# Statistics of x groups 1 and 2 issued behind the scaling of layer 0's queries

**Profile.** The page is one execution under the profiler, slowest core; times in us unless marked ns, Lnnn a source line. Parts: engine busy times, 40 slices in busy tenths (PEclk is TensorE's granted clock), DMA queues, the critical chain, the costliest instruction groups (busy, mean ns, idle before and its releaser), DMA issues.

```text
span 126.6 us, 3480 instructions; the slowest of 8 cores (122.2 to 126.6 us)
## 1 busy us (share of the span) xinstructions
PE 107.9 (85%) x1062; PEld 89.3 (71%) x1062; DVE 113.7 (90%) x330; ACT 92.3 (73%) x215; POOL 55.1 (44%) x42
## 2 busy tenths in 40 slices
PE   0143898999999999997994699899999999999990
PEld 0122362577999989896884589699998778668990
DVE  0888999997999999999979994899999999999962
ACT  2210949999999999999699957899997493455200
POOL 5047155198264320000004993069399999130000
PEclk9999999999999999999999559999999999999999
DMA  4689989999783029999403002000000000000002
GB/s 86 157 228 340 318 253 322 318 311 337 211 289 96 5 73 256 258 209 294 164 4 85 0 5 83 0 3 0 8 0 0 5 0 0 5 0 0 5 0 83
DMA packets 10965, 15.22 MB, mean 120 GB/s; under 512 B 579, under 2 KB 8900, under 8 KB 9924
## 3 DMA queue, kind: packets, MB, share of 16 engines
q1 hardware_dynamic: 10512, 14.62, 39.7%
q10 hardware_dynamic: 436, 0.39, 0.9%
HBM read 14.75 MB, written 0.26 MB: 119 GB/s over the span
## 4 chain that ended last, share of the span: by engine, by line
PE 64%; DMA 11%; SPq 8%; ACT 5%; issue 5%; DVE 4%; DVEq 0%; ACTq 0%
PE O L450 14%; PE S L407 9%; PE S L417 7%; PE S L418 7%; PE S L419 7%; DMA y_T<-yT 6%; SPq L304 6%; PE O L455 6%; PE O L459 5%; PE O L457 5%; DMA rows<-x_keys 5%; ACT wts L585 2%; ACT wts L599 2%; PE T L344 2%; DVE wts L798 1%
## 5 line engine op out<-in xcount | busy, mean ns | idle before, releaser
L798 DVE TENSOR_TENSOR wts<-adj,wts 128x1024 f32<-128x1024 f32 x32 | 39.0, 1218 | 1.4 <-ACT wts L599 1.1
L455 PE MATMUL O<-vals,wts 128*128 128x129 f16 x176 | 32.0, 226 | 1.9 <-DVE wts_lo L805 1.9
L989 POOL TENSOR_TENSOR key_scale<-sq_len,neg_half 128x4 f32<-128x4 f32 x8 | 28.0, 3507 | 9.7 <-DVE sq_len L775 9.7
L459 PE MATMUL O<-vals,wts_lo 128*128 128x129 f16 x176 | 32.1, 225 | 0.0
L592 ACT ACTIVATE wts<-S,key_scale 128x256 f32<-128x256 f32 (+1 forms) x52 | 23.3, 537 | 12.1 <-PE O L459 5.5
L457 PE MATMUL O<-vals,wts 128*128 128x128 f16 x176 | 32.0, 223 | 0.0
L417 PE MATMUL S<-q_T,keys 128*128 128x256 f16 (+1 forms) x92 | 26.8, 292 | 0.2
L419 PE MATMUL S<-q_T,keys 128*128 128x256 f16 (+1 forms) x92 | 26.8, 291 | 0.0
L418 PE MATMUL S<-q_T,keys 128*128 128x256 f16 (+1 forms) x92 | 26.8, 291 | 0.0
L805 DVE TENSOR_TENSOR wts_lo<-wts 128x1024 f16<-128x1024 f32 x22 | 26.5, 1218 | 0.2
L585 ACT ACTIVATE wts<-S,key_scale 128x256 f32<-128x256 f32 (+1 forms) x52 | 24.3, 604 | 0.0
(11 more groups left out here) (85 smaller groups left out, 149.7 us busy)
## 6 DMA issues: line engine op xcount, KB each, us to landing
adj<-adjT SPq DMA_DIRECT2D x8, 1024.0 KB, 12.7
y_T<-yT SPq DMA_DIRECT2D x8, 256.0 KB, 6.5
rows<-y_keys SPq DMA_DIRECT2D x8, 256.0 KB, 8.8
rows<-x_keys SPq DMA_DIRECT2D x7, 256.0 KB, 5.7
out<-x_res ACTq DMA_DIRECT2D x2, 128.0 KB, 1.8
x_res<-x_own SPq DMA_DIRECT2D x1, 128.0 KB, 2.3
x_res<-x_own ACTq DMA_DIRECT2D x1, 128.0 KB, 2.5
w_T<-WT SPq DMA_DIRECT2D x1, 64.0 KB, 5.3
```

The lines of the kernel that those rows point to most:

```text
L455: nc.tensor.matmul(o, hi[:, c], v[:, 0, 0:D + 1], start=first and j == 0 and u % HALF == 0, stop=False, skip_group_check=True)
L459: last = nc.tensor.matmul(o, lo[:, c], v[:, 0, 0:D + 1], start=False, stop=final and j == n - 1, skip_group_check=True)
L798: nc.vector.tensor_tensor(w, adj[:, t0:t0 + n, u0 * P:(u0 + un) * P], w, ALU.mult).then_inc(wts_ready, 1)
L989: nc.gpsimd.tensor_tensor(out_, in_, neg_half[:, 0:in_.shape[1]], ALU.pow).then_inc(ready, 1)
```

**Timings so far.**

- time, median of 3 runs: 127.82 us (126.66 to 128.78)
- profiled execution, span of the slowest core: 126.6 us (cores 122.2 to 126.6)
- PE (TensorE) busy: 107.9 us, 85%
- DVE (VectorE) busy: 113.7 us, 90%
- ACT (ScalarE) busy: 92.3 us, 73%
- POOL (GpSimd) busy: 55.1 us, 44%
- chain that ended last: PE 64%, DMA 11%, SPq 8%, ACT 5%, issue 5%, DVE 4%

**Reference program.**

```python
h = jnp.maximum(_layernorm(x, axis=-1), 0.0)
x = x + _L0_gnn_ref(h, adj, W, bias, b)     # layer 0
h = jnp.maximum(_layernorm(x, axis=-1), 0.0)
x = x + _L1_gnn_ref(h, y, adj)              # layer 1
# layer 0: A = h @ h.T / (|h| |h|.T) * b;  A = exp(tanh(A / 8) * 8) * adj
#          A = A / sum(A);  (A @ h) @ W.T + bias
# layer 1: softmax over the neighbours of cos(h, y);  0.5 * (P @ y) + 0.5 * h
```

**Modification.** On VectorE, `stats_x`, `mean_x` and `var_x` of groups 1 and 2 get beat -66; they had beats -70 to -67. `make_q0` and `take_rows` stay at beat -67, `var_x` of group 0 at -70, `stats_x` of group 3 at -64.

```diff
-    stats_x=[None, -70, -70, -64, -56, -56, -24, -1],
-    mean_x=[None, -69, -69, -62, -43, -40, -17, 2],
-    var_x=[-70, -68, -67, -59, -32, 5, 5, 11],
+    stats_x=[None, -66, -66, -64, -56, -56, -24, -1],
+    mean_x=[None, -66, -66, -62, -43, -40, -17, 2],
+    var_x=[-70, -66, -66, -59, -32, 5, 5, 11],
```

**Outcome.** The kernel now needs 0.76% more time.

The changed kernel takes 129.06 us (median of 22 runs) against 127.57 us for the kernel before (median of 22 runs). The ratio is 1.0076, 95% interval 1.0043 to 1.0109: 0.76% of 127.57, or 1.0 us slower. The medians are of all runs, while the ratio is of fast runs alone, those that lie within 1.5% of the fastest of their kernel (14 of 22 of the changed one), so it is smaller than the 1.2% between the medians.

| us, median of 8 cores | before | changed |
|---|---|---|
| `stats` of group 0 starts | 3.93 | 3.95 |
| queries' scaling starts (L750) | 9.98 | 8.62 |
| first scores start | 13.20 | 11.84 |
| normalisation of group 1 starts | 12.56 | 13.84 |
| shift of group 2 starts (L687) | 14.11 | 15.40 |

What follows compares the result with a forecast made beforehand. TensorE never pauses from about 20.6 to 50 us and VectorE is nearly as full, so that stretch's start and VectorE's masks bound the time. Terms -0.5 + 0.5 + 0.1 = +0.1 us gave 127.9 us, range 126.7 to 129.0.

Steps and rivals of the forecast that it cites:

- 0.1 us was summed up: Whole kernel: -0.5 us won at the start, +0.5 lost again waiting for the mask, +0.1 more, together +0.1 us.
- The queries come 1.85 us earlier: Start, on VectorE: queries' scaling at about 8.05 instead of 9.90, so queries, transposes and first scores some 1.85 us earlier.
- ScalarE's rectifying comes late, so only 0.5 us of it reaches the transposes: Group 2: rectifying starts near 15.4 instead of 14.52, transposes end near 17.8 instead of 18.38; 0.5 us won of 1.85.
- VectorE runs 1.0 us late: Start: VectorE idles during GpSimd's inverse length and waits for group 1's reciprocal root, about 1.0 us late from then on.
- VectorE's pause of 0.74 us ahead of the third mask takes up most of the lateness: VectorE's only pause, 0.74 us ahead of 30.02, meets the lateness of 1.0 us; 0.3 us stays.
- TensorE has 0.2 us of slack at the fourth mask: Mask ended at 35.66, fourth product ran from about 35.9; slack of 0.2 us does not cover 0.3 us, TensorE waits.
- The strongest way to slower: Pause at 30 us moves along with VectorE; the whole 1.0 us reaches masks and loads of y: 129.0 us.

**Why the prediction was right in its range and wrong in its sum.**

**The main cause of the measured loss is VectorE's lateness.** With the statistics of groups 1 and 2 behind the scaling, VectorE has nothing to do while GpSimd computes group 0's inverse length: it idles 1.19 us there on every core, and 0.16 us more for group 1's reciprocal root. The first mask starts 1.23 us later than before (25.00 against 23.77, medians of 8 cores), the third 0.68 us later, and the sixth product ends at 45.70 instead of 45.01 us. The kernel is slower by a ratio of 1.0076 (1.0043 to 1.0109), 1.0 us. With six useless statistics instructions added to VectorE behind the normalisation in the kernel before, and nothing else touched, the first mask started 1.47 us late, the sixth product ended at 45.75 us and the ratio was 1.0117 (1.0055 to 1.0179). With group 1's statistics, mean and variance back in front and group 2's alone behind, the idle time was gone, the sixth product ended at 44.96 us and the ratio was 1.0029 (0.9988 to 1.0069). From the first mask on VectorE sets the pace: on all 29 cores, of any of the five kernels, on which it had no pause ahead of the third mask, the sixth product ended 20.51 to 20.53 us behind the start of the first mask, however early TensorE had its scores ready.

The time, 127.9 us within 126.7 to 129.0, was forecast as no change, slightly slower. By the ratio, 127.82 us before become 128.8 us, within the range; the median of all runs, 129.06 us, lies 0.06 us above it. The change costs 1.0 us where 0.1 us was summed up, so that the time fell into the range is owed to the range's width of 2.3 us and not to the sum. Point by point:

- **The queries come 1.85 us earlier.** Right in kind, too large: 1.36 us in the median of the cores (9.98 to 8.62). Core 7, from which 1.85 was read, was the only one of the eight on which VectorE had also waited 0.30 us for group 2's load: there the scaling started 6.44 us behind group 0's first statistics, on the others 5.92 to 6.17 us, and with the change 4.66 to 4.67 us on all.
- **ScalarE's rectifying comes late, so only 0.5 us of it reaches the transposes.** The mechanism held, the size not: the shift of group 2 came 1.29 us later (15.40 against 14.11), and the transposes of group 2 started 0.12 us earlier (17.45 against 17.57).
- **VectorE runs 1.0 us late.** 1.28 us at the normalisation, 1.23 us at the first mask. Idle times account for 1.03 us on cores without a wait for the load (1.19 + 0.16 - 0.32); the rest lies between the moved instructions and was not taken apart. The Trainium skill, Perfetto Trace Analysis, section "Tensor Engine Instruction (MATMUL, LD_WEIGHTS)", says that VectorE's execution queue is strictly first in, first out. The trace agrees: group 1's statistics, which ran at 6.87 us in the kernel before, stood behind the scaling while VectorE idled until 8.39.
- **VectorE's pause of 0.74 us ahead of the third mask takes up most of the lateness.** Right: with VectorE delayed by hand, in the kernel before, 1.47 us at the first mask became 0.74 us at the third.
- **TensorE has 0.2 us of slack at the fourth mask.** This step failed. The third and fourth products were read as running without a pause from 33.97 to 37.83. Their row in the chain of the kernel before shows 3.85 us for 32 instructions. The same chain has a single product, and the pair of the fifth and sixth (start, us, what):

```profile
26.48 1.79 PE O L450 x16
...
41.34 3.64 PE O L450 x32
```

Twice 1.79 us is 3.58 us, and the later pair takes 3.64 us: most of the 0.27 us above 3.58 was already the wait for the mask. On core 7 the fourth product started not near 35.9 but at 35.81, 0.15 us behind the end of the fourth mask (35.66), and it starts 0.14 us behind it with the change (36.64 against 36.50). There was no slack, and for the same reason no gain of the start to set against the lateness: 1.23 - 0.73 = 0.50 us came through where 0.1 us was summed up.

- **Not foreseen: the second step's scores at half speed.** TensorE now idles 0.7 to 1.2 us between the transposes of groups 1 and 2, and on four of the eight cores of the changed kernel it then ran part of the second step's scores at half speed. On those four the sixth product ended 20.85 to 21.04 us behind the first mask instead of 20.51 to 20.53, so they lost 0.33 to 0.52 us more. With four useless matmuls in that gap all cores ran the scores at full speed, and the sixth product ended 0.23 us earlier in the median of the cores (45.47 against 45.70). That part did not show in the time, whose interval is wide: the ratio was 1.0103 (1.0038 to 1.0168).

0.50 us of VectorE's lateness that came through and 0.23 us of slow scores, the latter a median over cores with and without them, make 0.73 us, against 0.69 us measured at the sixth product. On the four cores whose scores ran at full speed it ended at 45.52 us in the median, 0.51 us later than before, and on the four whose scores ran at half speed at 46.04 us, 1.03 us later. Its end releases a load of y and, 0.71 us behind, one of `adj`, for which the eleventh mask waits up to 1.6 us on some cores, and up to 1.4 us in the kernel before. From 0.69 us to the 0.95 us by which the span of a core grew (124.3 to 125.25, medians over all runs of the cores with a mean granted clock above 0.99), 0.26 us stay unexplained. That these loads add it was argued from the waits and not tried. The strongest way to slower that was named, the whole lateness reaching the masks, did not happen on the path named; the pause worked as forecast.

**What to carry to other kernels.**

Work that waits for nothing but fills another engine's latency costs little where it stands. Here the 0.87 us of statistics, moved behind the wait for GpSimd, turned into 1.23 us of lateness at VectorE's first mask, of which 0.50 us reached the products. When two engines are both nearly full, first ask which one the products wait for: a run of instructions that lasts longer than their number times the duration of one (3.85 us here, against 3.58 us for twice one product and 3.64 us for another pair) can hide a wait, and a gain on the other engine is then worth nothing, as the scores that came 1.36 us earlier here. Read a gain from several cores, as the slowest core's start may hold a wait that the others don't have.

**What the runs showed of the hardware.**

A short idle time can put off TensorE's rise to full speed. In the changed kernel, core 6 ran group 1's transposes at full speed, sat idle for 1.13 us, and ran group 2's transposes and the second step's scores at full speed too. Core 7 (shown above) ran group 1's transposes at half speed, sat idle for 0.72 us, and then took 6.98 us for 12 matmuls of 512 columns from 18.10 on, with the first of them at half speed. Core 6:

```profile
15.65 0.68 PE L337 MATMUL T<-ident,rows 128*128 128x128 f32 x4
17.47 0.63 PE L337 MATMUL T<-ident,rows 128*128 128x128 f32 x4 [1.13 <-ACT rows L507]
17.93 1.88 PE L407 MATMUL S<-q_T,keys 128*128 128x512 f32 x4
```

Four such transposes take 1.09 us at the low clock (1.2 GHz) and 0.63 us at the high one (2.4 GHz), four matmuls of scores 3.75 and 1.88 us. The mean granted clock of both cores reads 1.000, so these durations tell it, and not that column. The other cores of this kernel divide in the same way: the four that were still at the low clock when the idle time began had slow scores, the four that had risen had not. With the gap filled, three cores were at the low clock in group 1's transposes (1.08 to 1.09 us for four), and all three ran the scores at full speed. One execution of each kernel shows this; a chance in when the clock rises is not ruled out. The Trainium skill, TensorE: Matmul & The Clock Gate, section "What's actually happening", says that the clock is held down by default and that activity releases it; the trace agrees, as filling the gap put all 8 cores at full speed in the second step.

The fall of the clock at the handover between the layers, on core 5 of the changed kernel (busy time of PE, PEld, DVE, ACT and POOL by stretch, then the granted clock, DMA share and GB/s):

```profile
70.00:72.00 2.00, 0.47 (x9) 0.51 (x10) 2.00 (x7) 1.91 (x6) 0.41 (x1) 1.00 0.54 124
72.00:74.00 2.00, 1.31 (x19) 1.04 (x16) 1.90 (x3) 2.00 (x8) 2.00 (x2) 0.66 0.03 11
74.00:76.00 2.00, 1.54 (x13) 1.51 (x14) 1.84 (x5) 2.00 (x7) 2.00 (x2) 0.50 0.00 0
76.00:78.00 2.00, 2.00 (x19) 1.88 (x18) 2.00 (x4) 1.82 (x10) 2.00 (x3) 0.50 0.00 0
```

TensorE was busy 0.47 of 2 us in the stretch ahead of the fall to half, and the clock stayed there while it was busy again. That core's span was 129.9 us, the others' 123.3 to 126.4. In the runs whose cores are on record, 14 of 176 cores of the changed kernel had a mean granted clock below 0.99, and 10 of 144 of the kernel before; of 0.975 or less, 8 and 2. Whether the change makes long falls more frequent stays open.
